# A graph layer's start reordered, and one more tile gathered row by row by SyncE

### What is the reference?

```python
xs = s @ W_up0 / f32(MUL) ** 0.5
xv = jnp.einsum('nmc,mk->nkc', v, W_up1) / f32(MUL) ** 0.5
ss, vv = xs[senders], xv[senders]
w = (silu(silu(emb @ w0 + b0) @ w1 + b1) @ w2 + b2).reshape(-1, 4, MUL)
m0 = w[:, 0] * ss
m1 = w[:, 1][:, :, None] * ss[:, :, None] * Y1[:, None, :]
m2 = w[:, 2][:, :, None] * vv
m3 = w[:, 3] * (jnp.einsum('emc,ec->em', vv, Y1) / SQ3)
msg_s = jax.ops.segment_sum(jnp.concatenate([m0, m3], axis=1), receivers, num_segments=N)
msg_v = jax.ops.segment_sum(jnp.concatenate([m1, m2], axis=1), receivers, num_segments=N)
x = _layernorm(x + concat(msg_s @ W_out0, msg_v @ W_out1) / scale)
```

### What does the change do?

ScalarE's queue no longer loads the last unit's `src` row (two small transfers); SyncE's queue does so first. Both engines then wait until the `src` of the first ten units has landed (three transfers) before either issues another load. In GpSimd's first batch each unit's gathers are followed by the scatters of the unit eight before, where before both units' gathers came first. SyncE gathers the last tile of ten units, every seventh from 27 to 90, where it was nine, every eighth from 27 to 91; the 128 rows come in seven steps of 20, 20, 20, 20, 16, 16 and 16.

```diff
-BY_ROW = tuple(range(27, UNITS, 8))
-ROWS_AT = (16, 16, 16, 16, 16, 16, 16, 16)
+BY_ROW = tuple(range(27, UNITS - 5, 7))
+ROWS_AT = (20, 20, 20, 20, 16, 16, 16)
@@ block.sync
+            rows, values = flat(src_first, src, 1)
+            load_last(sp, rows[FIRST - 1:FIRST, :], values, 1, first_in, pad=True)
+            sp.wait_ge(first_in, 16 * 3)
             load_main(sp, dst_raw, dst, 1, edges_in)
@@ block.gpsimd
                 for u in range(v + LAG, min(v + LAG + BATCH, UNITS)):
                     gathers(u)
-                for u in range(v, v + BATCH):
-                    scatters(u, orders[u - v])
+                    if v == 0:
+                        scatters(u - LAG, orders[u - LAG])
+                if v > 0:
+                    for u in range(v, v + BATCH):
+                        scatters(u, orders[u - v])
@@ block.scalar
             load_rows(act, rows[0:FIRST - 1, :], values, UNITS - FIRST, FULL, ROWE, first_in)
-            load_last(act, rows[FIRST - 1:FIRST, :], values, 1, first_in, pad=True)
+            act.wait_ge(first_in, 16 * 3)
             rows, values = flat(src_raw, src, 1)
```

### What does the profiler show before the change?

One profiled execution on the slowest core, in us unless ns is written; L12 is line 12 of the kernel. 1 busy time (PEld: TensorE's weight loads), 2 busy tenths in 40 slices (PEclk: granted clock), 3 DMA queues, 4 the chain that ended last, 5 costly groups with the idle time before them and its releaser, 6 DMA issues.

```text
span 1477.9 us, 29011 instructions
## 1 busy us (share of the span) xinstructions
PE 923.9 (63%) x6210; PEld 874.8 (59%) x6210; DVE 695.3 (47%) x2916; ACT 538.8 (36%) x1416; POOL 988.1 (67%) x799
## 2 busy tenths in 40 slices
PE   1276765766675674567567765658665765565893
PEld 1176665665675674566556755647554665555793
DVE  1574432454554554536425534544542652453484
ACT  1423322324443433344333432433333443333373
POOL 6447777777577677567656767657765675675775
PEclk7588887787788796778767778778877886866896
DMA  4467774343443344334334334424433433343444
GB/s 121 130 164 160 157 164 91 60 88 39 89 98 66 74 95 86 56 78 85 62 90 90 59 80 88 81 53 82 103 44 83 95 65 74 83 84 97 85 78 82
DMA packets 84582, 131.48 MB, mean 89 GB/s; under 512 B 17150, under 2 KB 68867, under 8 KB 83177
## 3 DMA queue, kind: packets, MB, share of 16 engines
q0 software_dynamic: 68528, 50.71, 26.2%
q1 hardware_dynamic: 15242, 77.95, 16.0%
q10 hardware_dynamic: 687, 1.39, 0.3%
HBM read 78.34 MB, written 77.24 MB: 105 GB/s over the span
## 4 chain that ended last, share of the span: by engine, by line
SPq 49%; issue 34%; DMA 7%; PE 5%; DVE 2%; another core or an unknown queue 1%; POOL 1%; ACT 1%; POOLq 0%; DVEq 0%; ACTq 0%
SPq L428 29%; SPq L424 6%; DMA acc<-in_x_dram 5%; SPq L357 4%; SPq L414 3%; DMA acc<-msg,index 2%; SPq L394 2%; PE ps_sum L656 1%; SPq L410 1%; PE ps_up L636 1%; SPq L446 1%; SPq L442 1%; POOL acc L542 1%; PE ps_msg L668 1%
## 5 line engine op out<-in xcount | busy, mean ns | idle before, releaser
L542 POOL DMA_INDIRECT acc<-msg,index x391 | 614.9, 1573 | 341.5 <-issue 277.0
L513 POOL DMA_INDIRECT sender<-in_x_dram,index x382 | 369.7, 968 | 136.4 <-issue 124.0
L748 ACT COPY sumT<-ps_sum 128x512 f32<-128x512 f32 x196 | 114.8, 586 | 542.8 <-remote 347.4
L1060 DVE TENSOR_TENSOR wts<-ps_wts,bias 128x512 f32<-128x512 f32 x98 | 67.7, 691 | 501.0 <-remote 335.4
L643 PE MATMUL ps_wts<-mlp,hid 128*128 128x128 f32 x784 | 130.2, 319 | 210.1 <-issue 139.9
L668 PE MATMUL ps_msg<-outw,sumT 128*128 128x64 f32 x1568 | 208.4, 288 | 63.1 <-issue 42.3
L656 PE MATMUL ps_sum<-same,mid 128*128 128x128 f32 x1568 | 243.8, 307 | 4.7 <-issue 4.0
L656 PEld LDWEIGHTS ps_sum<-same,mid 128*128 128x128 f32 x1568 | 238.1, 225 | 12.1 <-issue 4.5
L643 PEld LDWEIGHTS ps_wts<-mlp,hid 128*128 128x128 f32 x784 | 115.8, 227 | 217.1 <-issue 145.4
L668 PEld LDWEIGHTS ps_msg<-outw,sumT 128*128 128x128 f32 x1568 | 202.9, 207 | 66.0 <-issue 43.9
L811 ACT ACTIVATE normed<-total,shift,rstd 128x128 f32 x392 | 157.3, 481 | 79.4 <-DMA out_dram<-normed 61.4
(11 more groups left out here) (144 smaller groups left out, 989.7 us busy)
## 6 DMA issues: line engine op xcount, KB each, us to landing
acc<-in_x_dram SPq DMA_DIRECT2D x80, 312.5 KB
total<-acc SPq DMA_DIRECT2D x30, 832.0 KB
out_dram<-normed SPq DMA_DIRECT2D x29, 832.0 KB
by_row<-in_x_dram SPq DMA_DIRECT2D x1152, 0.5 KB
acc<-msg,index POOLq DMA_INDIRECT x391
sender<-in_x_dram,index POOLq DMA_INDIRECT x382
out_dram<-normed ACTq DMA_DIRECT2D x1, 832.0 KB
vec_raw<-in_edge_attr_dram SPq DMA_DIRECT2D x1, 576.0 KB
```

Of the source, the lines that this page charges most:

```text
L513: pool.indirect_dma_start(sender[:, u % SRING, i, :], None, x, bass.IndirectOffsetOnAxis(ap=index[:, u, 0, i:i + 1], axis=0)).then_inc(fet ...
L542: pool.indirect_dma_start(acc, bass.IndirectOffsetOnAxis(ap=index[:, v, 1, i:i + 1], axis=0), msg[:, v % RING, i, :], None, compute_op=ALU.add
L748: act.copy(sumT[:, b, 2 * r:2 * r + 2, :, :], ps_sum[r][:, :, :, :]).then_inc(sum_ready[r], 1)
```

### How long did it take before?

| | us |
|---|---|
| median of 3 runs | 1490.84 (1481.82 to 1494.97) |
| profiled execution | 1479.65, span 1477.9 |
| GpSimd busy | 988.1 (67%) |
| TensorE busy (matmul) | 923.9 (63%) |
| VectorE busy | 695.3 (47%) |
| ScalarE busy | 538.8 (36%) |
| 391 scatters, busy | 614.9 (1.573 each) |
| 382 gathers, busy | 369.7 (0.968 each) |
| first gather starts | 8.48 |

### What did the forecast say?

The prediction took GpSimd and the compute engines, waiting for each other in turn, to bound the steady part. It summed -2.5 (start), +0.5 (gather order) and -1.25 (tenth tile) to about -3 us: 1487 us, range 1474 to 1498.

### What happened to the run time?

Change in run time: +4.0%.

| | before | after |
|---|---|---|
| median of 10 runs each, us | 1491.44 | 1550.27 (1535.46 to 1558.19) |
| ratio, 95% interval | | 1.0398 (1.0352 to 1.0444) |
| profiled span, us | 1477.9 | 1552.3 |
| ScalarE's normalisation waited for stores, us | 61.4 | 106.4 |
| VectorE's statistics waited for loads, us | 14.4 | 40.4 |

The change made the kernel 4.0% slower, 59 us by the medians; 1487 us was forecast, 1474 to 1498. Some executions of any kernel here run slower as a whole, and the ratios leave them out, so a ratio can differ by up to 0.5% from the quotient of the two medians beside it.

The account below looks back on a forecast made before the run.

Parts of the forecast that it names:

- What bounds the steady part: Steady part: GpSimd and the compute engines wait for each other in turn; GpSimd issues 24.8 us per pair of units.
- SyncE's room: Tiles by rows: 48 rows took SyncE 34.83 us, so 128 take 93 us of about 97 in seven units; fits, barely.
- The way to the other side: Dense part: SyncE falls behind, its loads and stores come late, ScalarE and VectorE wait: 1510 us; slower by over 1%: 0.06.
- The start: Start of the kernel: VectorE's first cast comes 2.5 us earlier and the whole chain up to the first scatter with it: -2.5 us.
- The new order of the first two units' gathers and scatters: GpSimd's first batch: unit 9's four gathers (5.0 us) move between scatters of units 0 and 1: 0 to +2 us, say +0.5.
- One gather fewer for GpSimd: Tenth tile by rows: it takes one gather from GpSimd, -1.25 us.

### Why was the prediction wrong?

**The main cause.** SyncE now issues 128 single-row DMAs in the time of seven units, where it was eight, and it had no time left before. With only the change to the row tiles (ten of them, one in seven units) the kernel took 1542.58 us against 1489.18 us (ratio 1.0333), of the whole change's 1.0398. With the same tile positions, but 112 of each tile's 128 rows fetched, it took 1469.83 us. With nine tiles one in seven units, as many rows in all as before, the ratio was 1.0289. So it is the number of rows per unit that costs.

How the delay reaches the messages is read from the traces: SyncE's stores of finished rows and its loads of the next stand behind these DMAs in its program and come late, ScalarE waits for the stores and VectorE for the loads, in the middle of their work on the messages, and everything stops with them. In the changed kernel 76 rows stood ahead of one store, ScalarE stood still for 28.36 us and GpSimd for 35.83 us. How the loss divides between stores and loads is not shown. ScalarE's waits for stores went from 61.4 us before to 160.3 us with the row tiles alone, but they were 105.5 us in the kernel before with its rows in longer steps, which lost nothing.

**What bounds the steady part: half right.** The prediction took GpSimd and the compute engines, waiting for each other in turn, as the whole story, and SyncE as a helper that could not matter until it fell behind. It had fallen behind already. In the trace before, SyncE issues 1,152 rows between 261.6 and 1356.5 us, 0.95 us for each with the loads and stores between them, and the profile finds no wait of SyncE in that stretch, for a semaphore or a landing. The chain of work that ended last is on SyncE for 49% of the span; by line:

```profile
SPq L428 29%; SPq L424 6%; DMA acc<-in_x_dram 5%; SPq L357 4%; SPq L414 3%; DMA acc<-msg,index 2%; SPq L394 2%; PE ps_sum L656 1%; SPq L410 1%; PE ps_up L636 1%; SPq L446 1%; SPq L442 1%; POOL acc L542 1%; PE ps_msg L668 1%
```

Line 428 is the DMA of one row, line 424 the load of its number. Fetching 16 rows fewer per tile in the kernel before made it faster by 4.3% (1462.66 us against 1521.81 us, on another chip) and took ScalarE's wait for stores away altogether; SyncE then waited for others, 51 us in the same stretch.

**SyncE's room: the step that failed.** The prediction had 48 rows in 34.83 us, hence 128 in 93 us of about 97 in seven units, "it fits, barely". It priced the rows and left out what else SyncE does between them. A unit took (1281 - 352) / 62 = 15.0 us in the trace before (messages of units 20 and 82), so seven units are 105 us; but at the 0.95 us per row of the whole stretch, with its loads, stores and register instructions, 128 rows take 122 us. SyncE filled eight units, 120 us, with them and had nothing left to fit them into seven. The 34.83 us were also the cheapest of nine such stretches of 48 rows; the dearest took 45.47 us:

```profile
818.41 0.39 SPq L394 DMA_DIRECT2D total<-acc  x1
820.41 45.47 SPq L428 DMA_DIRECT2D by_row<-in_x_dram  x48
867.58 0.40 SPq L410 DMA_DIRECT2D out_dram<-normed  x1
```

The 17 us that this sum is short per tile overstate the loss, though: ten tiles would be 170 us, and the run with the row tiles alone lost 53 us. With them a unit took 15.9 us in the trace in place of 15.0 (first scatters of units 20 and 82), 0.95 us more for 2.3 rows more. That is 0.42 us for each further row, near the 0.41 us by which two rows are apart (median) where no gather is under way, and by it 70 units would lose 66 us, an estimate. So not all of the 0.95 us grows with the rows. The way to the other side was named, late loads and stores, at 1510 us; its size was too small by 40 us and its chance of 6% far too low.

**The start: the mechanism missed, the size small.** The prediction had the first cast 2.5 us earlier and the chain up to the first scatter with it, as VectorE went on at 47.63 us, just as the burst of gathers ended. The cast came 4.01 us earlier and the end of the burst 3.17 us, but VectorE went on at 49.81 us and the first scatter came 1.65 us later. The link that the prediction read was a coincidence: in five other traces with the start of before VectorE went on between 35.05 and 46.60 us, while the burst's last gather started between 46.51 and 47.71 us. What releases VectorE there stays open, and that is as far as the failure of this step is known. The new order of the first two units' gathers and scatters was sized rightly: 30.24 us from the first scatter to the third unit's, where it was 29.93 us (the prediction said 0 to 2 us more). With the start changed alone the kernel took 1496.82 us against 1489.18 us, ratio 1.0007 (0.9969 to 1.0046), the same. The whole change's 1.0398 (1.0352 to 1.0444) and the row tiles' 1.0333 (1.0268 to 1.0399) overlap, so no cost of the start inside the change is shown.

**One gather fewer for GpSimd: its gain can't be seen.** Nine tiles by rows at one in seven units gave 1.0289 (1.0238 to 1.0340) on one chip, ten gave 1.0333 (1.0268 to 1.0399) on another. What the tenth tile itself saves is below what these can tell apart; the density of the rows is what costs.

The Trainium skill, page "DMA: Bandwidth & Descriptors", section "Issuing engines are not separate DMA queues", says that spreading DMAs over engines saves only the time a sequencer takes to initiate them, "which is usually small relative to the DMA itself". In this case's trace it was not small where it counts: issuing 512-byte DMAs, 0.95 us apiece with all around them, filled SyncE from 262 to 1357 us, while the 16 DMA engines were 40% busy between 300 and 600 us.

### What carries over to other kernels?

An engine that only issues DMAs has no busy time on the page. Before giving it more, look for a place in the steady part where it waits. Here there was none, and 144 rows fewer made the kernel 4.3% faster. Price the new work by the whole stretch with all that stands between (0.95 us per row here), and not by its best part (0.73 us). Ask too what stands behind the new work in its program: here stores and loads, on which engines of the message path wait. Work taken from one engine (1.25 us of GpSimd per tile) is no gain if the engine that takes it over (52 us of SyncE for 128 rows even at 0.41 us each) is the one that paces the loop. And a sum of waits names a suspect, not a price: 105.5 us of ScalarE's waits cost nothing in one run, and 106.4 us stood beside a loss of 59 us in another.

### What was unexpected of the hardware?

A row's DMA costs SyncE more than twice as much while GpSimd issues gathers. In the run with the row tiles alone 16 rows took 6.79 us from 700.02 us on, among scatters, and 16 rows took 16.80 us from 712.18 us on, across most of a burst of gathers and the scatters behind it:

```profile
710.05 1.02 POOL L513 DMA_INDIRECT sender<-in_x_dram,index  x1 [0.30 <-issue]
711.38 0.97 POOL L513 DMA_INDIRECT sender<-in_x_dram,index  x1 [0.30 <-issue]
712.65 0.94 POOL L513 DMA_INDIRECT sender<-in_x_dram,index  x1 [0.30 <-issue]
...
718.89 0.94 POOL L513 DMA_INDIRECT sender<-in_x_dram,index  x1 [0.30 <-issue]
720.13 1.62 POOL L542 DMA_INDIRECT acc<-msg,index  x1 [0.30 <-issue]
```

Over the whole trace of the kernel before, rows that start during a gather or in the 0.30 us behind it are 1.33 us apart in the mean (209 of them), those that start so by a scatter 0.56 us (643), and the others 0.48 us (236). It is not the DMAs alone: from 383.3 to 396.2 us of that trace, across a burst of eight gathers and the scatters behind it, the instructions of SyncE, register instructions too, come in steps of about 0.70 us. VectorE, ScalarE and TensorE have idle times of 8 to 15.5 us whose release the profile gives as "remote" or "issue", many of them in or right behind such bursts. What a gather takes from the other engines' sequencers was not tried and stays open, as does the reason why one tile in seven units with 16 rows per unit (1,120 rows in all) ran 1.65% faster (interval 1.12 to 2.18%) than one in eight with the same 16 (1,152 rows).
